# Causal softmax attention beside a gated feed-forward: one softmax step at a time, products two steps later, three buffers of exponentials, output projection over the last group of heads

### What is the reference?

```python
xn = _layernorm(x, axis=-1)                        # x: (8, 2048, 1024), one row a core
# attention: 16 heads of 64, projected to 32 latent numbers a head
q, k, v = split(xn @ c_attn_w.T + c_attn_b)
q_lat, k_lat, v_lat = rope(q @ q2l_w.T), rope(k @ kv2l_w.T), v @ kv2l_w.T
att = einsum('bhql,bhkl->bhqk', q_lat @ wqk_w.T + wqk_b, k_lat) * 32 ** -0.5
att = softmax(where(causal, att, -inf))
y   = einsum('bhqk,bhkl->bhql', att, v_lat) @ l2o_w.T + l2o_b
s   = y.reshape(B, T, C) @ cproj_w.T + cproj_b
# feed-forward, int weights / 127
h = silu(xn @ wg.T) * (xn @ wu.T)                  # 3072 hidden
g = silu(h @ wd.T)
return x + s * g
```

### Which lines change?

The queue `late` is split. The down projections go out 24 matmuls ahead of the first step and then six in every step of the head groups 0 and 1, and eight in three of four steps of group 2; every fourth step of group 2 has one fold (`CF` or `BO`) in their place, which VectorE now reads out of PSUM instead of ScalarE. In group 3 each step has a listed part: three folds, the down projections of the last output tile in parts of 12 or 8, and the output projections of the first three query chunks, one a step. Only the eight of the last chunk stand after the last step. The products `A` of a step come two steps after its scores, for which a third buffer of exponentials lies in spent columns of `xnT`, later of `kT`. `finish_y` is cut in two: `F1` takes sums and values out of PSUM, and `F2`, with the reciprocal, stands behind the item of that step. The weights of the output projection go to spent columns of `vS` instead of the ring; the pieces of `xT` for the residual are loaded chunk by chunk between the stores of the output. The transposition of the last maxima (`NT`, 3) comes after the first down projection.

The new helpers are small: `probs(n)` picks the buffer of step n, `wcp_tiles` issues the loads of the projection weights, `fold_out` holds the two read-outs that ScalarE had. The diff, cut:

```diff
-        late += [("D", d, ch) for ch in range(4)]
-        if d == 5:
-            for g in range(4):
-                late += [("CF", g, 0), ("CF", g, 1), ("BO", g)]
-    for ch in range(4):
-        late += [("CP", d, ch) for d in range(NCT)]
+    last = NCT - 1
+    down = [("D", d, ch) for d in range(last) for ch in range(4)]
+    fold = []
+    for g in range(4):
+        fold += [("CF", g, 0), ("CF", g, 1), ("BO", g)]
     at = [0]
     def emit(queue, n):
...
@@ -238,7 +235,8 @@
     emit(first, 16)
     plan.append(("R", 15))
     weight = [4 * m_width(t, c) / 0.96 + 300 for (t, g, c) in M_UNITS]
-    per = sum(size[q[0]] for q in first) / sum(weight)
+    kept = 8
+    per = (sum(size[q[0]] for q in first) - kept) / sum(weight)
     owed = 0.0
     for n, (t, g, c) in enumerate(M_UNITS):
         plan.append(("M", n))
...
@@ -250,33 +248,67 @@
             whole(first)
             emit([("NT", t // 4 - 1)], 4)
     emit(first, 10 ** 6)
+    plan.append(("Z",))
+    emit(down, 24)
     emit([("NT", 3)], 4)
-    owed = 0.0
-    for n, (g, j, p) in enumerate(X_STEPS):
+    def products(n):
+        plan.append(("A", n))
+        g, j, p = X_STEPS[n]
+        if p == j:
+            plan.append(("F1", NJ * g + j))
+            return [("F2", NJ * g + j)]
+        return []
+    waiting = []
+    for n in range(3 * 36):
+        rest = []
         plan.append(("X", n))
-        owed = min(owed + (7.0 if p < j else 5.6), 14.0)
-        if not late:
-            continue
-        q = late[0]
-        if q[0] == "CP" and (g < 3 or j < 2 * q[2] + 2 or (j == 2 * q[2] + 2 and p < 2)):
-            continue
-        if q[0] in ("CF", "BO") and g < 2 or (g == 2 and j == 0):
-            assert q[0] == "D", q
-        left = size[q[0]] - at[0]
-        cost = 0.25 if q[0] == "BO" else 1.0
-        if left * cost <= owed + 1.5:
-            emit(late, left)
-            owed -= left * cost
+        if len(waiting) == 2:
+            rest += products(waiting[0])
+            waiting = waiting[1:]
+        waiting = waiting + [n]
+        if n == X_NO[(2, 0, 0)]:
+            plan.append(("CW",))
+        if n < X_NO[(2, 0, 0)]:
+            emit(down, 6)
+        elif n % 4 < 3:
+            emit(down, 8)
         else:
-            k = int(owed)
-            emit(late, k)
-            owed -= k
+            emit(fold, size[fold[0][0]])
+        plan += rest
+    end = list(fold)
+    parts = [size[q[0]] for q in fold]
+    for ch in range(4):
+        if ch == 0:
+            end += [("D", last, 0), ("D", last, 1)]
+            parts += [12] * 4
+        end += [("CP", d, ch) for d in range(NCT)]
+        parts += [4] * NCT
+        if ch < 2:
+            end += [("D", last, ch + 2)]
+            parts += [12] * 2 if ch == 0 else [8] * 3
+    for j in range(NJ):
+        for p in range(j + 1):
+            n = X_NO[(3, j, p)]
+            rest = []
+            plan.append(("X", n))
+            if len(waiting) == 2:
+                rest += products(waiting[0])
+                waiting = waiting[1:]
+            waiting = waiting + [n]
+            emit(end, parts.pop(0))
+            plan += rest
+    plan += products(waiting[0])
+    plan += products(waiting[1])
     plan.append(("E",))
-    emit(late, 10 ** 6)
+    emit(end, 10 ** 6)
     return items, plan
...
@@ -287,8 +319,8 @@
 FIRST_X = ITEM_NO[("D", 0, 0)]
 END_AT = PLAN.index(("E",))
 FIRST_E = 1 + max(e[1] for e in PLAN[:END_AT] if e[0] == "f")
-FB = [k % 2 if k < FIRST_X else 0 if k < FIRST_E else (0, 2, 3, 4)[(k - FIRST_E) % 4]
-      for k in range(len(ITEMS))]
+FB = [k % 2 if k < FIRST_X else 1 if ITEMS[k] == ("NT", 3) else
+      0 if k < FIRST_E else (0, 2, 3, 4)[(k - FIRST_E) % 4] for k in range(len(ITEMS))]
 FU = [FB[:k].count(FB[k]) for k in range(len(ITEMS))]
 LAST_1 = max(k for k in range(len(ITEMS)) if FB[k] == 1)
...
@@ -359,7 +389,13 @@
         def bank(b):
             return PS[:, b * 512:(b + 1) * 512]
-        pT = [pT0, pT1]
+        def probs(n):
+            if n % 3 < 2:
+                return (pT0, pT1)[n % 3][:]
+            if n < X_NO[(3, 0, 0)]:
+                return xnT[:, (NCT - 1) * T:NCT * T]
+            return kT[:, 2 * T:3 * T]
         slot = [ring[:, s * 1024:(s + 1) * 1024] for s in range(NSLOT)]
...
+            def load_xt(ch):
                 k = ITEM_NO[("D", 7, ch)]
                 sy.wait_ge(full[FB[k]], FU[k] + 1)
                 for d in range(NCT):
                     sy.dma_start(out=xt_piece(d, ch),
                                  in_=two(dram["xT"][d * 128:(d + 1) * 128, ch * 512:(ch + 1) * 512])
                                  ).then_inc(xt_in[ch], 16)
-            for n in range(32):
-                ch, d = n // 8, n % 8
-                sy.wait_ge(add_v, n + 1)
-                sy.dma_start(out=two(out_h[d * 128:(d + 1) * 128, ch * 512:(ch + 1) * 512]),
-                             in_=xt_piece(d, ch)).then_inc(out_st, 16)
+            def store(ch):
+                for d in range(NCT):
+                    sy.wait_ge(add_v, 8 * ch + d + 1)
+                    sy.dma_start(out=two(out_h[d * 128:(d + 1) * 128, ch * 512:(ch + 1) * 512]),
+                                 in_=xt_piece(d, ch)).then_inc(out_st, 16)
+            load_xt(0)
+            load_xt(1)
+            store(0)
+            load_xt(2)
+            store(1)
+            load_xt(3)
+            store(2)
+            store(3)
...
+                if e[0] == "f" and ITEMS[e[1]][0] == "BO" and ITEMS[e[1]][1] < 2:
+                    k = e[1]
+                    po.wait_ge(full[FB[k]], FU[k] + 1)
+                    wcp_tiles(ITEMS[k][1] + 2)
+                if e[0] == "CW":
+                    po.wait_ge(av_mm, X_NO[(2, 0, 0)])
+                    wcp_tiles(0)
+                    wcp_tiles(1)
                 if e[0] == "X":
                     n = e[1]
                     g, j, p = X_STEPS[n]
                     if p == j:
                         for hp in range(2):
-                            w = pT[n % 2][:, hp * 1024:(hp + 1) * 1024].rearrange(
+                            w = probs(n)[:, hp * 1024:(hp + 1) * 1024].rearrange(
                                 "p (h b q) -> p h b q", h=2, b=2)[:, :, :, 0:128]
                             po.wait_ge(x_ev, 2 * n + hp + 1)
                             po.affine_select(out=w, in_=w, pattern=[[0, 2], [0, 2], [1, 128]],
...
-                        w = W_NO[("CF", g, hh)]
                         if half == 0:
-                            pe.wait_ge(w_in[w % NSLOT], 16 * (w // NSLOT + 1))
-                        ins = mm(ps[hh * 64:(hh + 1) * 64, :], cst("l2o"),
-                                 slot[w % NSLOT][:, half * 512:(half + 1) * 512])
+                            pe.wait_ge(wcp_in[(2 * g + hh) % 4], 16 * (g // 2 + 1))
+                        ins = mm(two(ps[hh * 64:(hh + 1) * 64, :]), cst("l2o"),
+                                 wcp_half(g, hh, half))
                 elif kind == "BO":
                     if a == 0:
                         pe.wait_ge(set_v, 4)
                     for m in range(a, b):
...
-                    if e[1] >= 1:
-                        av(e[1] - 1)
-                elif e[0] == "E":
-                    av(len(X_STEPS) - 1)
+                elif e[0] == "A":
+                    av(e[1])
         def vector_prog(ve):
...
@@ -892,11 +960,27 @@
                 ve.wait_ge(y_v, 4 * idx + 1)
                 ve.scalar_tensor_tensor(Yc[:], Lc[:], bqk[:, 8 + g:9 + g], bank(1)[:, 0:256],
                                         ALU.mult, ALU.add).then_inc(y_v, 1)
+            def divide_y(idx):
+                g, j = idx // NJ, idx % NJ
                 ve.wait_ge(y_v, 4 * idx + 2)
                 ve.reciprocal(Lc[:], Lc[:]).then_inc(y_v, 1)
                 ve.wait_ge(y_v, 4 * idx + 3)
                 ve.tensor_tensor(qT[:, g * T + j * QC: g * T + (j + 1) * QC], Yc[:], Lc[:],
                                  ALU.mult).then_inc(y_v, 1)
+            def fold_out(it):
+                k = ITEM_NO[it]
+                ve.wait_ge(full[FB[k]], FU[k] + 1)
+                if it[0] == "CF":
+                    o = it[1] * 1024 + it[2] * 512
+                    ve.wait_ge(x_mm, 2 * X_NO[(2, 0, 0)])
+                    ve.tensor_scalar(kT[:, o:o + 512], bank(FB[k]), 0.5 * S127, None, ALU.mult
+                                     ).then_inc(done[FB[k]], 1)
+                else:
+                    ve.tensor_scalar(bo_sb[:, it[1] * 16:(it[1] + 1) * 16], bank(FB[k])[:, 0:16],
+                                     0.5 * S127, None, ALU.mult).then_inc(done[FB[k]], 1)
             def down_out(d, ch):
...
+                        row_max(n)
+                    for (ht, ch) in held:
+                        product(ht, ch)
                 elif e[0] == "f" and e[3] == LAST_MM[ITEMS[e[1]][0]]:
                     it = ITEMS[e[1]]
                     if it[0] == "U":
                         held.append((it[1], it[2]))
```

(97 more changed lines are left out.)

### Where does the old version spend its time?

How to read it: one execution, slowest core, us unless ns; L and a number is a source line. 1 busy time by engine, 2 the same in 40 slices (tenths; PEclk the granted TensorE clock), 3 DMA queues, 4 the chain that set the end, 5 groups by cost and what they waited for, 6 DMA issues and landing times.

```text
span 1057.3 us, 21996 instructions; the slowest of 8 cores (1052.4 to 1057.3 us)
## 1 busy us (share of the span) xinstructions
PE 927.5 (88%) x8236; PEld 392.0 (37%) x8236; DVE 620.4 (59%) x888; ACT 481.3 (46%) x645; POOL 96.5 (9%) x173
## 2 busy tenths in 40 slices
PE   1356799999999999999999889888899888989885
PEld 0122344444444444343343333333333333434332
DVE  3134353477898999988999943224332432244568
ACT  2157333322222222222222266666666668667770
POOL 2000002000000000000000011011110202010000
PEclk9988899999999999999999989999999996899999
DMA  8797527101121212122221301020110104205635
GB/s 168 174 187 158 93 41 106 16 1 22 21 40 22 40 21 41 26 36 31 32 39 22 41 2 25 9 32 1 32 31 2 31 2 73 39 2 168 193 105 176
DMA packets 53270, 60.77 MB, mean 57 GB/s; under 512 B 20144, under 2 KB 36528, under 8 KB 53168
## 3 DMA queue, kind: packets, MB, share of 16 engines
q0 software_dynamic: 15120, 27.62, 17.9%
q1 hardware_dynamic: 38048, 31.75, 11.3%
HBM read 74.39 MB, written 8.39 MB: 78 GB/s over the span
## 4 chain that ended last, share of the span: by engine, by line
PE 74%; DVE 8%; ACT 6%; issue 6%; DMA 2%; SPq 2%; POOL 1%; DVEq 0%; ACTq 0%; POOLq 0%
PE PS L563 74%; ACT pT L1055 4%; DVE Lc L896 2%; SPq L479 2%; POOL pT L556 1%; DVE Dc L908 1%; DMA hbuf<-x 1%; DVE hbuf L941 1%; DMA xnT<-hbuf 1%; ACT hbuf L1016 1%; DVE Yc L893 1%; DVE Lc L891 1%; DVE mp L876 1%; ACT L1009 0%; ACT pT L1078 0%
## 5 line engine op out<-in xcount | busy, mean ns | idle before, releaser
L563 PE MATMUL PS<-xnT,ring 128*128 128x512 bf16 x1536 | 364.9, 386 | 51.3 <-DMA xnT<-hbuf 36.8
L876 DVE TENSOR_REDUCE mp<-PS 128x2 f32<-128x1024 f32 (+3 forms) x320 | 325.8, 1061 | 46.7 <-PE PS L563 44.4
L1055 ACT ACTIVATE pT<-PS 128x1024 bf16<-128x1024 f32 (+1 forms) x288 | 264.3, 972 | 85.5 <-PE PS L563 84.6
L563 PEld LDWEIGHTS PS<-xnT,ring 128*128 128x128 bf16 x1536 | 141.6, 99 | 226.9 <-issue 85.9
L563 PE MATMUL PS<-hbuf,ring 128*128 128x512 bf16 x768 | 195.4, 395 | 20.5 <-DVE Dc L908 20.4
L1078 ACT ACTIVATE pT<-PS 128x512 bf16<-128x512 f32 x96 | 57.3, 597 | 141.1 <-PE PS L563 141.0
L1081 ACT ACTIVATE pT<-PS 128x512 bf16<-128x512 f32 x96 | 57.3, 596 | 135.4 <-PE PS L563 135.4
L563 PEld LDWEIGHTS PS<-hbuf,ring 128*128 128x128 bf16 x768 | 67.9, 100 | 113.1 <-issue 53.8
L563 PE MATMUL PS<-qT,kT 32*128 32x256 bf16 (+2 forms) x1280 | 90.5, 289 | 13.1 <-DVE hbuf L941 8.3
L891 DVE COPY Lc<-PS 128x256 f32<-128x256 f32 x32 | 13.6, 424 | 119.7 <-PE PS L563 119.7
L908 DVE COPY Dc<-PS 128x512 f32<-128x512 f32 x32 | 22.0, 689 | 99.3 <-PE PS L563 99.1
(11 more groups left out here) (65 smaller groups left out, 577.7 us busy)
## 6 DMA issues: line engine op xcount, KB each, us to landing
hbuf<-x SPq DMA_DIRECT2D x16, 512.0 KB, 6.8
hbuf<-xT SPq DMA_DIRECT2D x32, 256.0 KB, 5.2
out<-hbuf SPq DMA_DIRECT2D x32, 256.0 KB, 2.3
ring<-wg POOLq DMA_DIRECT2D x24, 256.0 KB, 3.7
ring<-wu POOLq DMA_DIRECT2D x24, 256.0 KB, 4.4
hbuf<-wqkv POOLq DMA_DIRECT2D x24, 256.0 KB, 5.4
ring<-wd POOLq DMA_DIRECT2D x24, 256.0 KB, 4.8
ring<-wcp POOLq DMA_DIRECT2D x8, 256.0 KB, 5.0
```

The costliest lines, as they stand in the source:

```text
L563: return pe.matmul(out, lhsT, rhs, start=start, stop=stop, skip_group_check=True)
L876: ve.tensor_reduce(mp_buf(t, g)[:, 2 * hp:2 * hp + 2, c], pr[:, :, 0:N], AX.X, ALU.max).then_inc(m_v, 1)
L1055: sc.activation(pT[n % 2][:, hp * 1024:(hp + 1) * 1024].rearrange("p (h q) -> p h q", h=2)[:, :, 0:N], PS[:, b * 512:(b + 2) * 512].rearrange(
```

### How fast was the old version?

| | before |
|---|---|
| timed runs, median (lowest to highest) | 1059.87 us (1058.17 to 1160.58) |
| span of the profiled execution, slowest core | 1057.3 us |
| spans of the eight cores | 1052.4 to 1057.3 us |
| mean granted TensorE clock, core by core | 0.959 to 0.966 |
| TensorE matmul busy | 927.5 us (88%) |
| VectorE busy | 620.4 us (59%) |
| ScalarE busy | 481.3 us (46%) |
| GpSimd busy | 96.5 us (9%) |

### What was expected?

TensorE was taken to set the pace in the softmax steps, with some 48 us of gaps; 17 + 7 + 2 + 2 + 10 - 3 = 35 us saved, so 1060 - 35 = 1025 us, range 1006 to 1046 us.

### Did it help?

The kernel now needs 2.8% less time.

The kernel after took 1028.69 us (median of 4 runs, 1027.32 to 1030.74) beside 1059.22 us of the kernel before on the same chip: ratio 0.9717, 95% interval 0.9699 to 0.9735, some 30 us. The profiled execution had a span of 1026.2 us on its slowest core and 1016.9 to 1026.2 us on the eight. In a few executions the cores of one die show a lower granted clock and the time is longer (one of the four of the kernel before took 1160.58 us and is counted in the 1059.22 us); all ratios, and the times given for the experiments, leave them out.

The account below looks back on a forecast made before the run.

Parts of the forecast that it names:

- The copy of the down projection: Softmax steps: TensorE's waits for VectorE's copy, queued behind the reciprocal, fall from 20.4 to about 3 us, 17 saved.
- Mask and exponentials: Softmax steps: waits of 6.8 + 8.5 us fall to about 8 with products two steps later, 7 saved.
- half empty fold steps: Counter-case: short folds keep the clock low, loads and reciprocal delay group 3; some 1045 us; 0.18 for within 2%.
- The transposition: Transposition of the last maxima: its 3.1 us hide behind the early down projection, 2 us saved.
- The output projections: Output projections moved under the steps: of their 8.3 us wait for read-out 6 stay, 2 us saved.
- the reciprocal still delays single steps: Output projections under the steps: the reason given for keeping 6 of the 8.3 us wait for read-out.
- The clock: Softmax steps: with folds spread to every fourth step and fewer waits, 10 of 17 us of missing clock come back.
- The loads of xT: Loads of xT now stand just ahead of their use: perhaps 3 us of stall, counted against the gain.

### Why was the prediction right, and where its terms were off?

The forecast was 1025 us, 35 us off; the measurement 1028.69 us beside 1059.22 us, 30 us off. The direction and the main cause were right; the shares of some parts were not, and the total came out near because their errors offset each other.

**The main cause.** VectorE's chain for a finished query block, with a reciprocal of 1.75 us, stood ahead of the read-out of the PSUM bank that the next item needs, and TensorE waited up to 2.2 us for that read-out. Cutting the chain so that the reciprocal comes behind the read-out is worth as much as the whole change. The kernel before with this alone took 1029.46 us (ratio 0.972), and the whole change without it 1060.53 us (ratio 1.0004, interval 0.9988 to 1.002). The Trainium skill, "VectorE: DVE Perf Modes", section "First, the fixed hardware budget", says that a reciprocal is an iterative division with a repeat count of 8. The trace agrees that it is dear: 1753 ns for 128 x 256 numbers beside 424 ns for a copy of that shape out of PSUM.

**The copy of the down projection: right.** The waits for it were to fall from 20.4 to 3 us. They fell to 0.4 us. This term was 2.6 us too cautious.

**Mask and exponentials: the step that failed in size.** They were to fall from 15.3 to about 8 us through products two steps later. The mask's went from 6.8 to 0.2 us, but those for exponentials rose from 8.5 to 12.4 us. The forecast named half empty fold steps among its risks, but for the clock alone; its sum had nothing for the waits they make. A step with only a fold, right behind the end of a down projection, gives TensorE too little to do: ScalarE has a tanh of 0.63 us and 1.9 us of exponentials in it, and TensorE waited 1.23 us in the step shown by the trace. Six dummy matmuls in each of the twelve fold steps took the waits in the third of the four groups of heads (group 2), where nine of the folds stand, from 10.2 to 0.7 us and the kernel to 1024.14 us, by the ratios to before (0.9666 and 0.9717) 5.4 us less with 72 matmuls more.

**The transposition: right in its wait, its clock not seen.** Its 3.1 us were to fall by 2. The wait is gone, and a new one of 1.1 us stands ahead of the early down projection, 2 us net. What the forecast did not see is that TensorE ran at half clock for 10.2 us from this wait on, in the kernel before (its slowest core), and not at all there in the kernel after. The forecast had counted that loss, 0.13 of 40 us, with the waits and folds among the steps; it is some 5 us, of which 3.3 us lie behind the first exponential (median of the cores) and stay when the chain alone is cut. No run moved the transposition alone.

**The output projections: near for their own wait, one term missing.** Their wait for the read-out went from 8.3 to 6.8 us (2 us were forecast). That the reciprocal still delays single steps held: the longest such waits, up to 1.4 us, come in the step behind it, where before the whole chain cost 2.5 us twice. The small difference is in part luck, since 3.3 us of waits in the tail went and the waits within the last group of heads (group 3) grew from 5.0 to 6.8 us. With fewer output projections left behind the last step, nothing covers the last query block's chain any more, and TensorE waits 3.7 us for it; before, sixteen matmuls of other chunks ran meanwhile. The tail still fell from 27.4 to 21.7 us. With one more chunk put back behind the last step the ratio was 0.978, 6.7 us more, which is the worth of laying it over the steps.

**The clock: right on balance.** 10 us were to come back. From the first step to the last exponential the loss fell from 22.2 to 6.8 us (medians of the cores, stages summed), and grew by 3.7 us in the tail, where most of it hides behind VectorE: 11.7 us net. The place was partly other than said. The folds standing together do lose 11 to 12 us of clock, and spreading them brings that to 3.4 us, though the waits of that group of heads are 10.2 us then, beside 4.6 us on the old queue with the same lag. Of the 6.9 us that came back in the first two groups, the cut chain alone gave 3.6, and 3.3 us belong to the slow stretch that begins at the transposition. That the waits for the copy pull the clock down is seen where the chain is whole in the new plan: a wait of 2.32 us is followed by matmuls at half clock, 2.34 us for five of a group whose six took 1.46 us.

**The loads of xT: wrong, and small.** 3 us of stall were forecast, and TensorE had no such wait. The loads of the projection weights took 2.0 us in their place.

**Where the rest of the change went.** The chain was cut, products came two steps later, the queue of items between the steps was planned anew, and the result is that of the first alone. On the old queue, cut chain and two-step lag together took 1019.72 us (ratio 0.962), 10 us less than the full change. So there the lag gains 10.6 us, with the mask's waits down from 8.4 to 0.2 us (in the new plan it is worth 17.6 us), and the new queue costs 10.3 us net, although laying one more chunk over the steps gains 6.7 us in it.

Where that cost lies is read from the stages, and it is not the folds of group 2: idle and slow clock there sum to 16.5 us on the old queue and 13.6 us in the change. It is group 3, which is 10.3 us longer in the change (100.7 beside 90.4 us) with as many projection matmuls, 192. Its losses are 12.5 us of waits and 3.4 us of clock, beside 5.5 and 0.0 us. With the folds filled, which include three in this group, these fell to 10.2 and 0.0 us; so a part is the fold steps. The waits for read-outs of output projections stay twice those of the old queue (6.6 beside 3.2 us, medians of the cores). Besides, the change's eight cores lie further apart (1016.9 to 1026.2 us beside 1013.5 to 1017.7 us), and the slowest of them counts. No run took the parts of group 3 alone, nor the smaller parts of the change, as the folds' read-out on VectorE, so the shares stay open.

### What carries over to other kernels?

When one engine reads out a single PSUM bank that another engine waits for, put every operation that nobody waits for soon behind the read-out, the long ones above all; that move of a few lines was worth as much here as the whole rewrite. When interleaving, give each slot enough matmuls to cover the other engine's full work in that slot, its odd extra operations included: a short slot costs its wait and then the slow clock behind it. Time each part of a change alone, since a net result of 30 us hid 10 us gained and 10 us lost. And count with the clock what a wait costs: behind the 3.1 us wait for the last maxima TensorE ran at half clock for 10 us.

### What did the runs show of the hardware?

The granted clock in all traces is only 1.0 or 0.5 of 2.4 GHz. The Trainium skill, "TensorE: Matmul & The Clock Gate", section "What's actually happening", names the same two levels, 2.4 and 1.2 GHz, and the traces agree. So a mean between them is a mix of both: 0.87 over 600 to 640 us in the kernel before is 10.2 us at half clock and the rest at full clock.

The unexpected part is how little idleness came before a fall. In the kernel after, TensorE had 0.41 us of fold matmuls, was idle for 1.23 us ahead of the next scores, and soon behind them ran eight matmuls in 3.07 us instead of 1.90 us. So a wait cost more than its length. The whole chain in the kernel after brought 18.7 us of waits and made the four groups 33.2 us longer, 1.8 times the waits; the cut chain in the kernel before took away 21.6 us of waits and 30.3 us of time, 1.4 times. The reverse was seen too: 72 matmuls without use, ahead of the folds, made the kernel 5.4 us faster.
